# A fused transformer layer with a two-expert FFN: which quarter of the tokens is computed densely, and routed steps taken in twos

## The edit

The dense unit becomes the last one (unit 3), and units 0 to 2 are routed. Routed groups are loaded, turned, copied and stored two at a time; an iteration of the FFN's list now holds two steps of either kind, and its first two are taken before the beats' rates count them (`LEAD`). The order of steps is 16 routed groups, two dense steps, eight routed groups, thirty dense steps. The dense unit's turned channels (`turn_x`) and gate weights (`turn_given`) use the state space's PSUM banks (`side`), the slots' turned blocks use `acc`, the sum of the dense steps uses `side`. The row scaling after the second norm moves from GpSimd to VectorE. The rates, the beats and the order of weight loads are other ones.

```diff
-DENSE_UNIT = 0
-PARTS = UNITS - 1
+DENSE_UNIT = 3
+ROUTED_UNITS = (0, 1, 2)
+PARTS = len(ROUTED_UNITS)
...
-WEIGHTS_AFTER = (-1, -1, -1, -1, 3, 3, 5, 7, 9, 10, 11, 15)
+WEIGHTS_AFTER = (-2, -2, -2, -2, -2, -1, 0, 1, 8, 9, 11, 11)
+GIVEN_AFTER = 8
+SPREAD_AFTER = 9
+X_PAIR = 3
+GIVEN_PAIRS = (4, 5)
 FFN_BEAT = 66
-FFN_RATES = (2, 2, 0, 1, 2, 2, 5, 3, 4, 4, 1, 5, 4, 2, 5, 3, 2, 3, 5, 4, 3, 5, 4, 2)
-POOL_ORDER = ("n0", "n1", "s1", "n2", "s2", "n3", "s3", "g1", "g2", "g3")
+FFN_RATES = (1, 2, 1, 0, 1, 1, 1, 2, 2, 1, 1, 1, 1, 1, 0, 1, 3, 1, 1, 0, 0, 0, 1, 2)
+POOL_ORDER = ("s0", "s1", "s2", "g0", "g1", "g2")
...
-DENSE_RUNS = (12, 0, 0, 20)
+LEAD = 2
+DENSE_RUNS = (0, 0, 2, 30)
...
-COMBINE_AFTER = (35, 37, 39, 43, 49, 58)
+COMBINE_AFTER = (13, 24, 25, 26, 27, 28)
...
+def piece_at(n):
+    return n // PIECES - LEAD, n % PIECES
...
+        slots_bank = acc[:, :]
+        result_bank = turn[:, :]
+        sum_bank = side[:, 0, 0:CW // 2]
+        x_bank = side[:, 0, :]
+        def given_bank(b):
+            return side[0:NE, 1 - b, :]
...
             def spread_given(i):
-                sp.wait_ge(mixed_done, ALL_STEPS - STEPS if i < GIVEN_LOADS // 2 else ALL_STEPS)
+                sp.wait_ge(given_stored, 16 * BH)
+                sp.wait_ge(mixed_done, ALL_STEPS)
...
-            for n in range(ROUTED):
+            for n in range(ROUTED // 2):
                 load_slots(n)
+                if n == GIVEN_AFTER:
+                    store_given()
+                if n == SPREAD_AFTER:
+                    for i in range(GIVEN_LOADS):
+                        spread_given(i)
...
# TensorE
+            def expert_piece(i, piece):
+                if piece in (0, 1) and 0 <= i < ALL_PAIRS:
+                    p = 2 * i + piece
+                    if ITEMS[p][0] == "routed":
                         for q in range(PAIRS):
+                            hidden(p, q)
                     else:
+                        hidden_dense(p)
+                if piece == 0 and i == X_PAIR:
+                    turn_x(DENSE_UNIT)
+                if piece == 0 and i in GIVEN_PAIRS:
+                    turn_given(GIVEN_PAIRS.index(i))
+                if piece == 2 and 1 <= i <= ALL_PAIRS:
+                    for p in (2 * i - 2, 2 * i - 1):
                         (result if ITEMS[p][0] == "routed" else result_dense)(p)
+                if piece == 3:
+                    if routed_pair(i + 2) is not None:
+                        turn_slots(routed_pair(i + 2))
+                    if i in TURN_AT:
+                        turn_sum(TURN_AT.index(i))
...
# VectorE
                 if which == 1:
-                    if u >= 1:
-                        dve.wait_ge(norm_done[1], u)
-                    dve.reciprocal(stats[:, 1, 2, :], stats[:, 1, 1, :]).then_inc(scale_done, 1)
+                    dve.wait_ge(raw_taken, u + 1)
+                    dve.tensor_tensor(n2[:, u % 2], n2[:, u % 2], scale, ALU.mult).then_inc(norm_done[1], 1)
                     return
...
+            def expert_piece(i, piece):
+                if piece in (0, 1):
+                    if 2 * i + 2 in DENSE_POS[:NE]:
+                        weigh(DENSE_POS.index(2 * i + 2) + piece)
+                if piece in (2, 3) and 0 <= i < ALL_PAIRS:
+                    gated(2 * i + piece - 2)
+                if piece == 1:
+                    for c, at in enumerate(COMBINE_AFTER):
+                        if at == i:
+                            combine(*divmod(c, COMBINES))
+                if piece == 3 and i in ADD_AT:
+                    add_sum(ADD_AT.index(i))
```

More of the change, by code:

```diff
@@ L42, in part_of @@
 def part_of(u):
-    return u - 1
+    return ROUTED_UNITS.index(u)
 def part_and_group(n):
@@ L56 @@
 ALL_GROUPS = ROUTED + DENSE
+ALL_PAIRS = ALL_GROUPS // 2
 EPS = 1e-5
@@ L69 @@
 BEAT = {
[L70 to L79, removed]
+    "relu": (1, 1), "sq1": (3, 3), "std1": (5, 4), "tanh_table": (0, 12), "turned": (8, 5), "tanh": (14, 6),
+    "keep": (15, 13), "half": (25, 22), "sqrt_table": (16, 12), "sq2": (18, 15), "std2": (19, 15), "h": (20, 21),
+    "center1": (2, 0), "turn": (7, 5), "d": (8, 5), "x": (9, 9), "b": (10, 12), "c": (15, 13), "out": (15, 14),
+    "center2": (16, 16), "turn_h": (18, 16), "count": (25, 25), "owner_row": (27, 29), "prelu": (0, 0),
+    "var1": (4, 0), "scale1": (4, 0), "xs": (9, 10), "bx": (11, 11), "scan0": (12, 13), "scan1": (12, 13),
+    "read": (13, 13), "residual": (15, 14), "var2": (17, 15), "scale2": (18, 17), "logits": (19, 17),
+    "mark0": (20, 17), "one0": (22, 18), "mark1": (23, 21), "one1": (23, 21), "place": (25, 22), "slots": (26, 26),
+    "spread": (26, 31), "owners": (29, 36), "weights": (24, 22), "dispatch": (0, 26),
 }
 ROUTING = ("count", "owner_row", "place", "slots", "spread", "owners")
-DENSE_WORK = ("dispatch", "x_turn", "x_taken", "given_turn0", "given_taken0", "given_turn1", "given_taken1")
+DENSE_WORK = ("dispatch",)
 MIX_LAG = 1
@@ L90 @@
 GATE_W_BEAT = 12
-SLOT_BUFS = 4
+SLOT_BUFS = 2
 ACT_BUFS = 4
-RES_LAG = 3
-WEIGHTS_AFTER = (-1, -1, -1, -1, 3, 3, 5, 7, 9, 10, 11, 15)
+WEIGHTS_AFTER = (-2, -2, -2, -2, -2, -1, 0, 1, 8, 9, 11, 11)
[3 more added lines that the diff above has]
+GIVEN_PAIRS = (4, 5)
 FFN_BEAT = 66
-FFN_RATES = (2, 2, 0, 1, 2, 2, 5, 3, 4, 4, 1, 5, 4, 2, 5, 3, 2, 3, 5, 4, 3, 5, 4, 2)
-POOL_ORDER = ("n0", "n1", "s1", "n2", "s2", "n3", "s3", "g1", "g2", "g3")
+FFN_RATES = (1, 2, 1, 0, 1, 1, 1, 2, 2, 1, 1, 1, 1, 1, 0, 1, 3, 1, 1, 0, 0, 0, 1, 2)
+POOL_ORDER = ("s0", "s1", "s2", "g0", "g1", "g2")
 PIECES = 4
 WEIGHT_BUFS = 8
-RES_BUFS = 4
+RES_BUFS = 2
 GIVEN_LOADS = 4
-DENSE_RUNS = (12, 0, 0, 20)
-FIRST_TURN = 23
+LEAD = 2
+DENSE_RUNS = (0, 0, 2, 30)
+FIRST_TURN = 19
 def items():
@@ L134, in due @@
 def due(name, m):
-    units = range(1, UNITS) if name in ROUTING else (DENSE_UNIT,) if name in DENSE_WORK else range(UNITS)
+    units = ROUTED_UNITS if name in ROUTING else (DENSE_UNIT,) if name in DENSE_WORK else range(UNITS)
     return [u for u in units if m - unit_end(u) == BEAT[name][u == LAST]]
@@ L156, in expert_pieces_at, with routed_pair @@
     first = sum(FFN_RATES[:k])
[L157 to L172, removed]
+    return [piece_at(i) for i in range(first, first + FFN_RATES[k])]
+def routed_pair(i):
+    kind, g = ITEMS[2 * i] if 0 <= i < ALL_PAIRS else ("", 0)
+    return g // 2 if kind == "routed" else None
+END_AT = tuple(DENSE_POS[(c + 1) * NE - 1] // 2 + 1 for c in range(2))
 TURN_AT = (max(END_AT[0] + 1, FIRST_TURN), END_AT[1])
@@ L181, in out_order @@
     order = []
-    routed = [(u, m) for u in range(1, UNITS) for m in range(COMBINES)]
-    for n in range(ALL_GROUPS + RES_LAG + 1):
+    routed = [(u, m) for u in ROUTED_UNITS for m in range(COMBINES)]
+    for n in range(ALL_PAIRS + 2):
         order += [part for part, at in zip(routed, COMBINE_AFTER) if at == n]
@@ L273, in build_layer @@
         weight = sb("weight", [P, UNITS, UT, 2])
-        slots = sb("slots", [P, SLOT_BUFS, GB, D])
-        slots_t = sb("slots_t", [P, 2, PAIRS, P])
+        slots = sb("slots", [P, SLOT_BUFS, 2 * GB, D])
+        slots_t = sb("slots_t", [P, 2, 2 * PAIRS, P])
         silu = sb("silu", [P, 2, 2, PAIRS * P])
         act = sb("act", [P, ACT_BUFS, 2, PAIRS * P])
-        res = sb("res", [P, RES_BUFS, GB, D])
+        res = sb("res", [P, RES_BUFS, 2 * GB, D])
         back_v = sb("back_v", [P, PARTS, UT, 2, D])
@@ L284, in build_layer @@
         dispatch = sb("dispatch", [P, 2, UT, NE])
-        given_t = slots[0:NE, :, :, :].rearrange("p (b n) g d -> p b (n g d)", b=BH)
+        given_t = mixed[0:NE, 0]
         sum_t = sb("sum_t", [P, 2, CW // 2])
@@ L328, in build_layer @@
         diff_done, half_done = sem("diff_done"), sem("half_done")
-        raw_taken, scale_done = sem("raw_taken"), sem("scale_done")
+        raw_taken = sem("raw_taken")
         scattered = [sem(f"scattered{i}") for i in range(PARTS)]
@@ L371, in count_bank @@
         def count_bank(u):
-            return (side[:, 1] if u == LAST else turn)[:, 0:(UT + 1) * NE]
+            return turn[:, 0:(UT + 1) * NE]
         def owner_bank(u):
-            return (side[0:1, 1] if u == LAST else turn[0:1])[:, CW - SHARED:CW]
+            return turn[0:1, CW - SHARED:CW]
         def own_expert(block):
@@ L451, in spread_given, with load_slots @@
                                  given_dram[b, e, :].unsqueeze(0).broadcast_to([D, NE // GIVEN_LOADS, CW])).then_inc(ld_given[i], 16)
-            def load_slots(n):
-                r, g = part_and_group(n)
+            def load_slots(i):
+                r, g = part_and_group(2 * i)
                 if g == 0:
                     sp.wait_ge(scattered[r], 16 * 2 * UT)
[L457 to L461, removed]
+                if i >= SLOT_BUFS:
+                    sp.wait_ge(sturned, i - SLOT_BUFS + 1)
+                sp.dma_start(slots[:, i % SLOT_BUFS, :, :],
+                             slots_dram[r][g * GB * P:(g + 2) * GB * P, :]
```

(186 more changed lines are left out.)

## The computation

```python
h = tok(x)                     # per batch: q,k,v; (d_gamma * q k^T) v; Wo; prelu      x: (4, 1, 1024, 64) f32
h = h + ssm(layernorm(h))      # A = 1-sigmoid(delta); scan over the 1024 tokens; C*state; Wy
h = h + ffn(layernorm(h))

def ffn(x):                    # 16 experts, hidden 128, all f32
    probs = softmax(x @ gate_w + gate_b)
    top_probs, top_idx = top_k(probs, 2);  top_probs /= sum(top_probs)
    dispatch = sum(one_hot(top_idx, 16) * top_probs[..., None], -2)
    hidden = silu(x @ w1[e]) * (x @ w2[e])          # for each expert e
    return sum_e dispatch[..., e] * (hidden @ w3[e])
```

## The kernel as it stood

| | |
|---|---|
| time, median of 3 runs | 260.15 us (260.13 to 260.38) |
| profiled execution: time / span | 260.38 / 258.6 us |
| TensorE (PE) busy | 233.9 us (90%) |
| VectorE (DVE) / ScalarE (ACT) busy | 161.0 (62%) / 122.2 us (47%) |
| GpSimd (POOL) busy, nearly all indirect DMA | 103.6 us (40%) |
| mean granted TensorE clock | 0.979 of full speed |
| chain that ended last | PE 49%, DVE 17%, issue 12%, POOL 11%, ACT 7% |

### Profiler output for the unedited kernel

One profiled execution on the slowest core, in us unless ns is written; L12 is line 12 of the kernel. 1 busy time (PEld: TensorE's weight loads), 2 busy tenths in 40 slices (PEclk: granted clock), 3 DMA queues, 4 the chain that ended last, 5 costly groups with the idle time before them and its releaser, 6 DMA issues.

```text
span 258.6 us, 4757 instructions
## 1 busy us (share of the span) xinstructions
PE 233.9 (90%) x1645; PEld 137.5 (53%) x1645; DVE 161.0 (62%) x282; ACT 122.2 (47%) x286; POOL 103.6 (40%) x123
## 2 busy tenths in 40 slices
PE   8999999999799997875698889999999999968993
PEld 7643233324333432224363366888888888635661
DVE  0265267596889779993989987742233248735644
ACT  2221235917586485408362567445556554421441
POOL 5000000000100010477803878067777777777750
PEclk9999999999999999999689999999999999997999
DMA  5999991000000490003399214457977635513211
GB/s 156 342 386 383 269 200 56 0 0 3 3 0 5 106 222 4 10 20 86 109 200 207 52 48 129 122 135 177 213 169 169 129 69 109 107 25 69 48 23 41
DMA packets 46374, 29.74 MB, mean 115 GB/s; under 512 B 33072, under 2 KB 41456, under 8 KB 45840
## 3 DMA queue, kind: packets, MB, share of 16 engines
q1 hardware_dynamic: 30608, 23.15, 35.2%
q10 hardware_dynamic: 12672, 3.15, 5.5%
q0 software_dynamic: 3072, 3.15, 5.1%
HBM read 20.46 MB, written 8.98 MB: 114 GB/s over the span
## 4 chain that ended last, share of the span: by engine, by line
PE 49%; DVE 17%; issue 12%; POOL 11%; ACT 7%; DMA 2%; DVEq 0%; ACTq 0%; POOLq 0%
POOL back_v L566 11%; PE acc L809 8%; PE ring L795 7%; PE ring L1006 6%; PE ring L958 5%; PE acc L1019 4%; PE turn L977 4%; DVE mixed L1138 3%; PE side L838 3%; PE ring L752 2%; DVE dg L1288 2%; ACT squares L610 2%; PE side L768 2%; DVE state L1182 2%; DVE drive L1173 1%
## 5 line engine op out<-in xcount | busy, mean ns | idle before, releaser
L556 POOL DMA_INDIRECT slots<-n,slot_i x48 | 49.2, 1024 | 42.9 <-DVE slot_i L1248 29.2
L1275 DVE TENSOR_TENSOR act<-ring,silu 128x512 f32<-128x512 f32 x56 | 38.4, 689 | 43.5 <-ACT silu L675 43.0
L566 POOL DMA_INDIRECT back_v<-results,slot_i x48 | 46.4, 966 | 14.6 <-issue 14.3
L675 ACT ACTIVATE silu<-ring 128x512 f32<-128x512 f32 x56 | 33.3, 597 | 37.0 <-PE ring L1006 32.3
L1138 DVE TENSOR_TENSOR mixed<-ring,dg 128x1024 f32<-128x1024 f32 x32 | 38.3, 1217 | 8.7 <-PE ring L795 8.7
L546 POOL TENSOR_TENSOR n<-n,stats 128x512 f32<-128x512 f32 x4 | 4.2, 1046 | 86.9 <-DVE stats L1156 86.8
L809 PE MATMUL acc<-mixed,v 128*64 128x512 f32 x128 | 33.4, 613 | 0.1
L795 PE MATMUL ring<-kq 64*128 64x512 f32 x128 | 32.3, 612 | 0.0
L1006 PE MATMUL ring<-nT,w_sb 64*128 64x256 f32 x128 | 23.0, 439 | 9.6 <-DVE dg L1288 6.0
L977 PE MATMUL turn<-w_sb,act 128*128 128x64 f32 (+1 forms) x192 | 26.5, 281 | 0.0
L977 PEld LDWEIGHTS turn<-w_sb,act 128*128 128x128 f32 x192 | 23.2, 191 | 3.2 <-issue 0.7
(11 more groups left out here) (160 smaller groups left out, 321.1 us busy)
## 6 DMA issues: line engine op xcount, KB each, us to landing
dg<-dgT SPq DMA_DIRECT2D x8, 512.0 KB, 7.3
dg<-given SPq DMA_DIRECT2D x8, 512.0 KB, 8.4
slots<-zeros SPq DMA_DIRECT2D x3, 1024.0 KB, 14.0
w_shared<-w SPq DMA_DIRECT2D x48, 64.0 KB, 2.2
slots<-slots SPq DMA_DIRECT2D x24, 128.0 KB
results<-res ACTq DMA_DIRECT2D x24, 128.0 KB, 2.4
w_sb<-w SPq DMA_DIRECT2D x2, 1024.0 KB, 14.7
xs<-xT SPq DMA_DIRECT2D x4, 256.0 KB, 6.3
```

The source lines that it names most:

```text
L556: pool.indirect_dma_start(out=slots_dram[r], out_offset=bass.IndirectOffsetOnAxis(ap=slot_i[:, r, k, i:i + 1], axis=0), in_=n2[:, u % 2, i ...
L566: pool.indirect_dma_start(out=back_v[:, r, i, k, :], out_offset=None, in_=results_dram[r], in_offset=bass.IndirectOffsetOnAxis(ap=slot_i[: ...
L675: s.activation(silu[:, n % 2], hidden_banks(n)[:, :, 0:PAIRS * P], ACT.Silu).then_inc(silu_done, 1)
L1275: dve.tensor_tensor(act[:, n % ACT_BUFS], hidden_banks(n)[:, :, PAIRS * P:2 * PAIRS * P], silu[:, n % 2], ALU.mult).then_inc(act_done, 1)
```

## Timing with the edit

New time over old: 1.0252, so slower.

The changed kernel takes 267.5 us against 260.2 us of the kernel before on the same chip: 1.0252 times as long (95% interval 1.0216 to 1.0287). I had forecast 251.0 us.

The account below looks back on a forecast made before the run. TensorE was taken to bound the kernel nearly everywhere; the terms 4 + 3.5 + 1.5 + 2 - 3 = 8 us faster, somewhat more if the state-space idle time went entirely, led to 251.0 us, range 242.5 to 258.5.

Parts of the forecast that it names:

- a table that is loaded late: First dense steps: they wait for a weight table loaded only behind the third part's slots, 2 us back.
- The gap of 3.5 us near the end: 215 to 234 us: no combine blocks VectorE any more, so 3.5 us of TensorE's idle time go.
- the restart at a low clock: Near the end: the restart at a lower clock, 3.47 against 1.93 us, goes and gives 1.5 us.
- Pairs: Routed groups: pairs give larger copies on ScalarE, but TensorE already sets the pace, so perhaps 2 us gained.
- The 1 us for the combines: Last steps: the combines bunched there cost 1 us.
- the sum without the table: Whole kernel: gains of 4, 3.5, 1.5 and 2 us less 1 us for the combines, 10 us faster.
- state-space term: 117 to 155 us: VectorE loses twelve weighings (8.9 us), so 4 of TensorE's 8.5 us of idle time go.
- The strongest way to slower: State-space stage: routed slots or weights too late to fill it, displaced work falls behind, about 267 us; slower 0.13.

## Review

### Why the prediction was wrong

**The main cause.** The kernel became 7 us slower because of where the change put the spread of the gate's weights over the partitions, 4 MB in eight transfers of 512 KB. The kernel before issued them in two halves, at 86 and 129 us, when no result was being stored; the changed kernel issues all eight from 170 to 176 us, in the midst of the routed groups. The first dense steps' weights, the slots of the last routed unit and the stores of results all need the DMA engines then. Two stores took 24.9 and 22.8 us to land instead of 3.4 (the median), slots up to 20.0 instead of 3.5, and TensorE waited 7.2 and 7.1 us and twice restarted at a lower clock. With each of the eight transfers cut to a sixteenth of its bytes (which leaves the last unit's output wrong) and nothing else in the program changed, the kernel took 250.2 us instead of 267.5. A late spread follows from the change itself: the dense unit is now the last one, and its gate's weights were worked out by 159 us and stored at 165.7 us.

**The step that failed.** The prediction did see that the first dense steps would wait for a table that is loaded late, and put 2 us on it, with no row for that size. TensorE's wait for the table alone was 7.2 us, as VectorE stood 10.1 us until the first quarter had landed; even with only that quarter issued there, TensorE waited 4.9 us. And the term counted only the consumer of the table, which it took to be loaded behind all of the third part's slots. In fact two of that part's four slot loads stood behind it, and the stores of results beside it, so the larger harm was to work that does not use the table. A store of results held its buffer for 25 us, ScalarE, which runs its list in order, stood 10 us at the next copy, and TensorE stood 7.1 us behind ScalarE and the late slots. In all, with the lower clock, the burst cost 17 us (267.5 against 250.2).

**The other terms.** In the state-space stage I expected 4 us of TensorE's idle time to go, because VectorE loses the weighings: VectorE's work fell from 31.2 to 25.4 us, but only 1.4 us of idle went. The gap of 3.5 us near the end, where VectorE stood in a combine waiting for a gather, did vanish, and with it the restart at a low clock, 1.7 us. Pairs were put at 2 us: a routed group fell from 2.35 to 2.18 us where a pair's products run in one go (a pair takes 4.35), by my estimate some 2.5 us for the 16 groups behind the state-space stage. Together about 9 us, and the kernel with the small spread was 10 us faster than before; these readings are no complete account of the 10. The 1 us for the combines did not show as a wait of TensorE. So the sum without the table was about right (10 us, as forecast), though its state-space term was nearly three times too large. That the rest made up for it is in part luck. The sum itself, 8 us, gives 252.2 us; the 251.0 took about one more.

**The rival.** The strongest way to slower that I named gave 267 us, close to the measured time, but by another mechanism: that routed slots or weights would be too late to fill the state-space stage and most of the displaced work would fall behind it. They did fill it: TensorE was busy 30.9 of 38 us there, more than before. The agreement of the time is chance.

**What the runs ruled out.** With four result buffers the kernel took 266.3 us and TensorE waited 6.4 us for slots instead; with the two early dense steps put last it took 269.4 us with one wait of 17.9 us for slots; with three quarters of the spread put behind the last slots it took 271.1 us, as a store stood behind them for 18.1 us. Each took one wait away and another took its place. The late three quarters together with four result buffers took 262.9 us. Taking away all three causes of waiting (the whole spread behind the last slots, four buffers, no early dense steps) gave 259.7 us, 8 of the 17 us back, and there the issue of a store itself held ScalarE for 11.86 us. A form of the change that has the full spread and reaches 250 us was not found.

Trainium skill, "DMA: Bandwidth & Descriptors", section "Issuing engines are not separate DMA queues": transfers started by different engines end up on the same DMA engines and interleave. The trace agrees: stores issued by ScalarE took up to 24.9 us to land, where the median is 3.4, while the spread issued by SyncE was in flight. Why interleaving did not let the small stores through sooner is not shown by these runs.

### What to carry to other kernels

Before a large transfer is moved, list what else has to pass the DMA engines while it drains, stores and small loads of other queues too, and price each at the burst's whole drain time, not at its own. In these runs more buffers or another order mostly changed which wait showed. Look for a stretch in which nothing that an engine soon needs is in flight, as the kernel before had; where the data is not ready in time for one, as here, that belongs in the price of the change. A store issued from a compute engine puts that engine at risk, as the issue itself can be held (11.86 us here).

### What the runs showed of the hardware that I had not expected

- The issue of a 256 KB store on ScalarE's queue, 0.37 us as a rule, took 11.86 us at 193.6 us, when SyncE had issued eight transfers of 512 KB between 183.0 and 188.4 us (all of the spread behind the last slots), 6.24 us behind six of them (three quarters put there), and 3.31 us behind eight where the changed kernel has them, with four result buffers. In all three it was the third store issued since that burst began; the first two took 0.37 to 0.39 us to issue. So further result buffers move the wait from the buffer to the issue. What limit stands behind this, no run shows. Trainium skill, "DMA: Bandwidth & Descriptors", section "Issuing engines are not separate DMA queues", calls the issuing time on the sequencer "usually small relative to the DMA itself"; in the case of 6.24 us it was half of the 11.8 us from the start of this store's issue to its landing.
- After the two waits of TensorE of 7.2 and 7.1 us the granted clock was 0.56 of full speed for the next 3.3 and 4.6 us, near the lower of its two levels: 3.40 us for a pair's first products instead of 1.99. A wait of 7 us so cost about 8.5.
